# A window attention in six overlapping steps: which engine issues k, the maxima's rows and x, and where a quad's sums stand

**Profiler page.** One profiled execution on the slowest core, in us unless ns is written; L12 is line 12 of the kernel. 1 busy time (PEld: TensorE's weight loads), 2 busy tenths in 40 slices (PEclk: granted clock), 3 DMA queues, 4 the chain that ended last, 5 costly groups with the idle time before them and its releaser, 6 DMA issues. The chain is left out here.

```text
span 9203.4 us, 325731 instructions
## 1 busy us (share of the span) xinstructions
PE 7776.0 (84%) x142834; PEld 4190.3 (46%) x142834; DVE 4207.5 (46%) x4219; ACT 4451.1 (48%) x4967; POOL 1535.4 (17%) x2469
## 2 busy tenths in 40 slices
PE   6994887877878787877788799979998999888886
PEld 2442666666666565665666522223333333332232
DVE  2444544445544444544545333335554555444343
ACT  3552444444444444444444466644443444355554
POOL 2333000000000000000000144430000000022222
PEclk9996988889998999989989899999999999999998
DMA  9994444444444444444444366654444445466665
GB/s 271 275 279 115 116 108 114 116 107 115 114 113 115 112 109 114 114 111 111 114 116 114 87 155 155 157 135 158 151 158 138 154 154 157 134 181 179 174 179 156
DMA packets 1091068, 1319.37 MB, mean 143 GB/s; under 512 B 155600, under 2 KB 890576, under 8 KB 1073520
## 3 DMA queue, kind: packets, MB, share of 16 engines
q1 hardware_dynamic: 917488, 881.88, 38.7%
q0 software_dynamic: 135552, 402.80, 14.1%
q10 hardware_dynamic: 36864, 16.79, 0.8%
HBM read 688.88 MB, written 557.06 MB: 135 GB/s over the span
## 5 line engine op out<-in xcount | busy, mean ns | idle before, releaser
L744 DVE TENSOR_REDUCE at_top<-at_ps_s 128x16 bf16<-128x1024 f32 x1024 | 1257.5, 1228 | 1326.9 <-PE at_ps_s L571 1325.4
L682 ACT ACTIVATE at_probs<-at_ps_t 128x1024 f32<-128x1024 f32 x1024 | 1047.7, 1023 | 1224.5 <-PE at_ps_t L586 1217.6
L1011 PE MATMUL layer_ps<-layer_x_parts,layer_taps 128*128 128x512 f16 x4644 | 1176.0, 397 | 255.0 <-DVE layer_x_parts L1228 238.3
L1011 PE MATMUL layer_ps<-layer_h_parts,layer_taps 128*128 128x512 f16 x4644 | 1113.3, 381 | 14.2 <-DVE layer_y L1248 14.2
L571 PE MATMUL at_ps_s<-at_ks,at_qs 96*64 96x128 f16 x16384 | 704.3, 231 | 330.9 <-DMA at_qs<-qk_scratch 277.1
L586 PE MATMUL at_ps_t<-at_qs,at_ks 98*64 98x128 f16 x16384 | 697.2, 228 | 235.7 <-issue 163.2
L1234 DVE TENSOR_TENSOR layer_h_parts<-layer_hidden,layer_h_parts 128x2048 f16<-128x2048 f32 (+1 forms) x195 | 443.8, 2276 | 948.7 <-ACT layer_h_parts L1199 948.7
L1011 PEld LDWEIGHTS layer_ps<-layer_x_parts,layer_taps 128*128 128x128 f16 x4644 | 424.4, 99 | 957.3 <-issue 336.3
L1187 ACT ACTIVATE layer_hidden<-layer_ps,layer_bias 128x2048 f32<-128x2048 f32 (+1 forms) x195 | 383.2, 1965 | 962.0 <-PE layer_ps L1011 962.0
L613 PE MATMUL at_ps_sums<-at_probs,at_sum_marks 128*32 128x64 f32 x32768 | 644.0, 229 | 177.8 <-issue 177.7
L1228 DVE TENSOR_TENSOR layer_x_parts<-layer_x,layer_x_parts 128x2176 f16<-128x2176 f32 (+1 forms) x195 | 468.6, 2403 | 575.3 <-ACT layer_x_parts L1179 575.1
(11 more groups left out here) (104 smaller groups left out, 9460.5 us busy)
## 6 DMA issues: line engine op xcount, KB each, us to landing
layer_x<-y SPq DMA_DIRECT2D x128, 1088.0 KB, 6.4
qk_scratch<-at_qk SPq DMA_DIRECT2D x256, 512.0 KB, 3.5
y<-layer_y POOLq DMA_DIRECT2D x248, 512.0 KB, 7.5
at_ks<-qk_scratch SPq DMA_DIRECT2D x1536, 64.0 KB
at_qs<-qk_scratch SPq DMA_DIRECT2D x768, 128.0 KB
pos_x<-in_x SPq DMA_DIRECT2D x512, 128.0 KB, 9.4
y<-pos_y POOLq DMA_DIRECT2D x512, 128.0 KB, 7.0
at_x<-y SPq DMA_DIRECT2D x128, 512.0 KB, 5.2
```

Source lines behind the costliest of these rows:

```text
L682: nc.scalar.activation(probs[(STEPS * vc + i) % 3][:, :, :], scores_t[:, :, :], ACT.Exp).then_inc(probs_ready, 1)
L744: nc.vector.tensor_reduce(top[half][:, :, 2 * (i % 4):2 * (i % 4) + 2].rearrange("q k j -> q j k"), scores[:, :, :].rearrange("q j (k m) - ...
L1011: last = nc.tensor.matmul(out[:, t, :], taps[:, wpart, t // 2, shift, :], src[:, bank_slots(t, shift), part, 2:2 + QW], start=(shift == 0 ...
```

**Starting point.**

| | before |
|---|---|
| median of 3 runs (lowest, highest) | 9212.09 us (9211.22, 9242.11) |
| the profiled execution, its span | 9205.12 us, 9203.4 us |
| PE, PEld, DVE, ACT, POOL busy over the span | 84%, 46%, 46%, 48%, 17% |
| stretch 2000 to 3000 us (attention): PE, DVE, ACT, POOL busy | 800.31, 493.34, 476.04, 88.25 us |
| the same stretch: granted TensorE clock, DMA share | 0.91, 0.47 |
| the same stretch: maxima (L744, eight per unit) | 237 of 1228 ns |
| store of z by GpSimd (L497) | 128 of 860 ns |
| subtraction on GpSimd (L490) | 128 of 2119 ns |

**Task.**

```python
# x: [4, 16, 512, 512] f32; layer 0, then three residual 3x3 convolutions
x = x + depthwise_conv3x3(x) + pos_b
win = windows_8x8(affine(x))                        # [16384 windows, 64 tokens, 16]
q, k, v = split(win @ qkv_w.T + qkv_b, heads=2)     # head size 8
attn = softmax(q * 8 ** -0.5 @ k.T)                 # 64 x 64 for each window and head
x = x + (attn @ v) @ proj_w.T + proj_b
x = x + gelu(affine(x) @ fc1_w.T + fc1_b) @ fc2_w.T + fc2_b
for w1, b1, w2, b2 in three_layers:
    x = x + conv3x3(relu(conv3x3(x, w1) + b1), w2) + b2
```

**Change tried.** SyncE keeps q's store and loads. GpSimd issues x's loads, k's store and its twelve loads, the four transfers of the maxima's rows of each half, and z's store, now in two halves. GpSimd does so in one fixed order behind its subtraction: x's load and the second half's rows once both halves of k are ready, k's store, half of z, k's loads, the other half of z, the first half's rows. q and k have a semaphore each. On TensorE the sums of a quad stand one step behind its weighting, there are four buffers of probabilities in place of three, and the reciprocal, normalization, projection and residual addition move one step later.

```diff
         top_t = [sb(f"top_t{s}", [HEADS * PAIRS * WPH, 2, TOK], F16) for s in range(2)]
-        probs = [sb(f"probs{i}", [P, 2, 512]) for i in range(3)]
+        probs = [sb(f"probs{i}", [P, 2, 512]) for i in range(NPROBS)]
...
-        stack_in = [sem(f"stack_in{s}") for s in range(3)]
+        q_in, k_in = ([sem(f"{n}_in{s}") for s in range(3)] for n in "qk")
...
-            def load_x(v, s):
-                sp.dma_start(xt[s][:, :, :], window(x, v, 1)).then_inc(x_in[s], 16)
-
-            def place_rows(count, s, half):
-
-                sp.wait_ge(top_ready, count)
-                n = PAIRS * WPH
-                for h in range(HEADS):
-                    for side in range(2):
-                        sp.dma_start(qs[s][KROWS + h:KROWS + h + 1, side, half].rearrange("k p w n -> k (p w) n"),
-                                     top_t[half][h * n:(h + 1) * n, side, :]).then_inc(rows_in[half], 16)
-
...
             sp.wait_ge(cleared, 8)
 
             def move(u, c, k):
-                if within(u, 0, UNITS - 2):
-                    if within(u, 4, UNITS - 2):
-                        sp.wait_ge(z_ready, HALVES * (u - 3))
-                    load_x(u + 2, (c + 2) % UN)
-                if has_c(u):
-                    place_rows(HALVES * (u - 1), (c - 2) % 3, 1)
                 if has_x(u):
                     s, hold = c % 3, c % 2
-                    for which, stored, low_at in ((1, k_stored, 2), (0, q_stored, 4)):
-                        if which == 0 and has_s(u):
-                            place_rows(HALVES * (u - 1) + 1, (c - 1) % 3, 0)
-                        sp.wait_ge(qk_low, 4 * u + low_at)
-                        sp.dma_start(scratch[hold, which].rearrange("a h p n -> p a h n"), qk[:, which, :, :, :]).then_inc(stored, 16)
-                        sp.wait_ge(stored, 16 * (u + 1))
-                        for part in range(PARTS):
-                            low = int(part == 1 + (1 - which))
-                            for side in range(2):
-                                rows = scratch[hold, which, low].rearrange("h (p r) n -> r (h p) n", r=2 * C)
-                                k0 = part * 2 * C + side * C
-                                if which == 0:
-                                    sp.dma_start(qs[s][k0:k0 + C, side].rearrange("k h p w n -> k (h p) (w n)"),
-                                                 rows[side * C:(side + 1) * C]).then_inc(stack_in[s], 16)
-                                else:
-                                    for h in range(HEADS):
-                                        a = side * C + h * HD
-                                        sp.dma_start(ks[s][k0 + h * HD:k0 + (h + 1) * HD, h].rearrange("k h p w n -> k (h p) (w n)"),
-                                                     rows[a:a + HD]).then_inc(stack_in[s], 16)
-                elif has_s(u):
-                    place_rows(HALVES * (u - 1) + 1, (c - 1) % 3, 0)
+                    sp.wait_ge(qk_low, 4 * u + 4)
+                    sp.dma_start(scratch[hold, 0].rearrange("a h p n -> p a h n"), qk[:, 0, :, :, :]).then_inc(q_stored, 16)
+                    sp.wait_ge(q_stored, 16 * (u + 1))
+                    for part in range(PARTS):
+                        for side in range(2):
+                            rows = scratch[hold, 0, int(part == 2)].rearrange("h (p r) n -> r (h p) n", r=2 * C)
+                            k0 = part * 2 * C + side * C
+                            sp.dma_start(qs[s][k0:k0 + C, side].rearrange("k h p w n -> k (h p) (w n)"),
+                                         rows[side * C:(side + 1) * C]).then_inc(q_in[s], 16)
             run(sp, move)
 
         @block.gpsimd
         def _(pool):
             for t in qs + ks:
                 nc.gpsimd.memset(t[:, :, :, :, :, :], 0.0).then_inc(cleared, 1)
+
+            def load_x(v, s):
+                pool.dma_start(xt[s][:, :, :], window(x, v, 1)).then_inc(x_in[s], 16)
+
+            for v in range(2):
+                load_x(v, v)
+            pool.wait_ge(cleared, 8)
+
+            def store_z(v, s, part):
+                rows = slice(part * R // 2, (part + 1) * R // 2)
+                pool.dma_start(window(z, v, 0)[:, rows], zt[s][:, rows, :]).then_inc(z_out[s], 16)
+
+            def place_rows(s, half):
+
+                n = PAIRS * WPH
+                for h in range(HEADS):
+                    for side in range(2):
+                        pool.dma_start(qs[s][KROWS + h:KROWS + h + 1, side, half].rearrange("k p w n -> k (p w) n"),
+                                       top_t[half][h * n:(h + 1) * n, side, :]).then_inc(rows_in[half], 16)
...
                                             ALU.subtract).then_inc(x_low, 1)
+                if has_c(u):
+                    pool.wait_ge(top_ready, HALVES * (u - 1))
+                if has_x(u):
+                    pool.wait_ge(qk_low, 4 * u + 2)
+                if within(u, 0, UNITS - 2):
+                    if within(u, 4, UNITS - 2):
+                        pool.wait_ge(z_ready, HALVES * (u - 3))
+                    load_x(u + 2, (c + 2) % UN)
+                if has_c(u):
+                    place_rows((c - 2) % 3, 1)
+                if has_x(u):
+                    s, hold = c % 3, c % 2
+                    pool.dma_start(scratch[hold, 1].rearrange("a h p n -> p a h n"), qk[:, 1, :, :, :]).then_inc(k_stored, 16)
+                    pool.wait_ge(k_stored, 16 * (u + 1))
                 if has_rest(u):
-                    s = (c - 3) % 2
                     pool.wait_ge(z_ready, HALVES * (u - 2))
-                    pool.dma_start(window(z, u - 3, 0), zt[s][:, :, :]).then_inc(z_out[s], 16)
+                    store_z(u - 3, (c - 3) % 2, 0)
+                if has_x(u):
+                    for part in range(PARTS):
+                        rows = scratch[hold, 1, int(part == 1)].rearrange("h (p r) n -> r (h p) n", r=2 * C)
+                        for side in range(2):
+                            for h in range(HEADS):
+                                a, k0 = side * C + h * HD, part * 2 * C + side * C + h * HD
+                                pool.dma_start(ks[s][k0:k0 + HD, h].rearrange("k h p w n -> k (h p) (w n)"),
+                                               rows[a:a + HD]).then_inc(k_in[s], 16)
+                if has_s(u):
+                    pool.wait_ge(top_ready, HALVES * (u - 1) + 1)
+                if has_rest(u):
+                    store_z(u - 3, (c - 3) % 2, 1)
+                if has_s(u):
+                    place_rows((c - 1) % 3, 0)
...
             def score(u, c, k, i):
                 s, half = (c - 1) % 3, i // 4
                 if i == 0:
-                    pe.wait_ge(stack_in[s], 16 * STACK_LOADS * (floor(c, k, -1, 3) + 1))
+                    pe.wait_ge(k_in[s], 16 * K_LOADS * (floor(c, k, -1, 3) + 1))
+                    pe.wait_ge(q_in[s], 16 * Q_LOADS * (floor(c, k, -1, 3) + 1))
...
                 last.then_inc(pv_done, 1)
+
+            def add_up(v, quad):
+
+                second = quad % 2
                 if second == 0 and (quad > 0 or within(v, 1, UNITS)):
                     pe.wait_ge(inv_whole, HALVES * v + quad // 2)
                 for g in range(SB):
                     for t in range(4):
...
@@ -625,22 +647,26 @@
                         qk_job(u, c, i)
                     if i == 0 and has_c(u):
                         turn(HALVES * (u - 1), 1)
-                    if i == 1 and has_rest(u):
+                    if i == 2 and has_rest(u):
                         spread_inv(HALVES * (u - 2), HALVES * (u - 1) if has_c(u) else None)
-                    if i == 2 and has_rest(u):
-                        project(HALVES * (u - 2))
                     if i == 4 and has_s(u):
                         turn(HALVES * (u - 1) + 1, 0)
                     if i in (4, 5) and has_s(u):
                         v_job(u, c, i - 4)
-                    if i == 5 and has_c(u):
+                    if i == 6 and has_c(u):
                         spread_inv(HALVES * (u - 2) + 1, HALVES * (u - 1) + 1 if has_s(u) else None)
-                    if i == 6 and has_c(u):
-                        project(HALVES * (u - 2) + 1)
                     if i == 0 and has_rest(u):
                         weigh(u - 3, (c - 3) % UN, 3)
+                    if i == 1 and has_rest(u):
+                        add_up(u - 3, 3)
                     if i in (2, 4, 6) and has_c(u):
                         weigh(u - 2, (c - 2) % UN, i // 2 - 1)
+                    if i in (3, 5, 7) and has_c(u):
+                        add_up(u - 2, i // 2 - 1)
+                    if i == 3 and has_rest(u):
+                        project(HALVES * (u - 2))
+                    if i == 7 and has_c(u):
+                        project(HALVES * (u - 2) + 1)
...
-                if i >= 3 or within(u, 3, UNITS + 2):
-                    act.wait_ge(sums_done, 4 * v + quads_before)
```

(80 more changed lines are left out.)

**Predicted.** TensorE was taken to bound the attention stage, busy 80% of the stretch at a granted clock of 0.91. The terms summed as 9212 - 249 - 170 - 115 + 50 = 8728, so 8730 us was predicted, range 8510 to 9080.

**After the run.** The edit cost 3.2% of the run time.

The changed kernel took 9518.4 us (9505.96 to 9556.01, 4 runs) against 9227.1 us of the kernel before on the same chip: 1.032 times as long, 95% interval 1.028 to 1.036. The profiled execution has a span of 9521.4 us, 318 us more than before.

The account below looks back on a forecast made before the run.

Parts of the forecast that it names:

- q's wait: Attention stage, first score group of a unit waiting for the q stack: 1.94 us per unit, all 249 us taken as gain.
- The charge for late rows: Attention stage, maxima's rows coming late to a step: a cost of 0.4 us per unit, 50 us.
- the step at which GpSimd's work was called free: GpSimd in each unit: about 24 issues, 15 us, some 21 us in all; k lands with 2 to 3 us to spare.
- 170 us from a faster clock: TensorE after q's wait: some 5 us at slow pace cost 2 us in two units of three, 170 us gained.
- 115 us from the sums in the odd steps: TensorE's idle time ahead of the transposed scores: moved sums fill 0.9 us of 1.4 us per unit, 115 us.
- The slower way that was named: GpSimd's issues take 0.86 us, its chain outlasts the unit, a unit takes 36 us: about 9490 us; chance of slower 0.10.

**Why the prediction was wrong.**

The forecast was 8730 us, faster; the kernel took 9518.4 us, 3.2% longer than before.

**The main cause.** GpSimd's fixed order (x's load and four rows ahead of k's store) brought k's loads late, to the moment at which SyncE, now free of the rows, issues q's early ones. Both loads together fill the 16 DMA engines, TensorE's next instructions come late through the same engines, and it stops in the middle of groups, with no semaphore to wait for: idle time without a releaser rose from 444 us to 773 us over the attention, by 329 us. All of TensorE's idle time there rose by 255 us (955 to 1210), so what else the change gained and lost is 74 us of gain. With k's store and loads alone put back on SyncE, and the two bursts 9 to 14 us apart, the changed kernel took 9073.9 us, and that idle time was 319 us. With the transfers moved and the sums left where they were, it took 9699.3 us, and the idle time was 801 us. With five of q's six loads left out, and everything on GpSimd as in the change, it took 8842.5 us, and the idle time was 292 us. With q's loads held until k's had landed the idle time was 248 us, but q then came too late for 440 us, and the time was 9475.7 us.

**Right: q's wait goes away.** The prediction took the whole wait of a unit's first scores for q as gain (249 us). It was 277 us over the attention and is gone; 19 us for k, once at the start, and 64 us for the maxima's rows came in its place. The charge for late rows, 50 us, was near the 64, but with luck: with k back on SyncE the rows cost 165 us, and 81 us with one of q's loads.

**Wrong: the step at which GpSimd's work was called free.** The prediction added up GpSimd's issues and concluded that "k then lands roughly 27 us after the unit's start, with 2 to 3 us to spare". The issue price was even better than assumed (12 loads in 6.74 us, 0.56 us each, against 0.63; the eight stores in 4.92 us, from which that was read, are 0.62 each). But it looked only at when the data are needed, not at what else is in flight then. Before, k's loads were issued at 3009.40 and q's at 3021.59 us; the change moves k's later and q's earlier, and in its trace both start at 3041. The median landing of one k load was 6.9 us in the changed kernel, and 3.4 us with q held back. The Trainium skill says this of issuing engines (DMA: Bandwidth & Descriptors, Issuing engines are not separate DMA queues): transfers of all engines run on the same 16 DMA engines and interleave, and a second issuer saves only issue time. The trace agrees: from 3044 to 3048 us of one unit the two queues are booked with 72.4% and 32.2% of the 16 engines' time, together all of it and more, since packets on one engine overlap.

**Wrong: 170 us from a faster clock.** The prediction expected the half-pace stretches to go with q's wait. The granted clock of the stretch went from 0.91 to 0.90, since the new stops have the same effect: after one of 3.28 us, 16 transposed scores took 1.06 us instead of 0.64. With one load of q, where the stops fell from 171 to 71 us per 1000, the clock was 0.98.

**Mis-sized: 115 us from the sums in the odd steps.** The new order alone, with the transfers as before, gained 17 us (9188.9 against 9205.7). It did take 92 us of idle time without a releaser and the 70 us of waiting for exponentials away, but waits for the low parts of q and k grew from 56 to 122 us and those for v's copies from 9 to 101 us. In the changed kernel these two took 129 and 132 us.

**The slower way that was named** had a time near the measured one (9490 us, and 36 us for a unit, measured 36.2), but not its mechanism, so that was luck: it needed issues of 0.86 us and a GpSimd chain longer than the unit. The loads of k took 0.56 us to issue, and the scores waited for k only once, for 18.5 us.

No wait names an instruction as the thing waited for, but the instruction queue's packets do show it. From 2000 to 3000 us of the changed kernel, 37 stops of 0.5 us or more (157.6 us in all) fall between two matmuls or weight loads of one line, with no other TensorE instruction between. Every one ends 1.2 to 1.9 us after a 16 KiB packet of the instruction queue has landed. From one of these stops to the next TensorE runs a whole multiple of 256 instructions, but for four places, 49 more, about once in each turn of the loop over six units. So TensorE stops where a block of 256 instructions ends and goes on when the next block is there. That the loads make the packets late is shown by the runs that take the loads apart, and by the time: 148 of the 171 us of stops in the stretch begin 6 to 10 us after k's first load.

**What to carry to other kernels.**

Before a transfer moves to an idle engine's queue, write down when it will be issued and what else is in flight at that moment: an idle issuer adds no bandwidth, and a serial queue that looks like the bottleneck may be what keeps two bursts apart. In a kernel with tens of thousands of small TensorE instructions per millisecond, two overlapping bursts can cost more than the data wait that they remove (here 329 us against 258). In this kernel the gain lay in moving the rows, x and z, with the sums in the odd steps, while k and q stayed in one queue: that was 1.3% faster than before.

**What the runs showed of the hardware.**

TensorE's own instruction traffic is a DMA customer that can be starved: it stops at the end of a block of 256 instructions until the next block's packet has landed, as the 37 stops above show. In the stretch from 2000 to 3000 us of the changed kernel the instruction queue moved 192 packets and 3.15 MB, while TensorE ran 46,353 instructions. The Trainium skill says (Runtime: NRT & Kernel Launch, Instruction fetch mechanics) that instructions are refilled in blocks of 16 KiB, 256 instructions each, through the sequencer's own DMA queue, and that this is mostly hidden. By its figure 46,353 instructions are an estimated 181 blocks; the trace agrees with that and with the 256, but not with "hidden": single stops in the stretch lasted up to 8.4 us.

In that stretch a block's packet landed a median of 2.5 us after TensorE had begun the block ahead of it; ahead of 24 stops of over 2 us it took a median of 7.5 us, and until such a packet started, data packets were booked with 96% to 114% of the 16 engines' time. A mean DMA share of 0.47 before and 0.50 after says little of this. Full engines are not needed for every stop: in the kernel before, seven stops of over 2 us in the same stretch came at 56% to 115%.

And a stop costs twice, since TensorE's granted clock then falls from 2.4 to 1.2 GHz: it was 0.53 in the 3 us from 3050 and 0.50 in the 3 us from 3053, after 1.00 from 3035 to 3050. After three other stops, of 4.9, 4.4 and 8.4 us, it was 0.50 for 3 us as well (from 2032, 2064.5 and 2212).
